# Second edge stage of a graph network: attributes in five rows, spread over the lanes by a matmul, and bucket numbers in PSUM

## Chip, cores and metric

One core of one Trainium2 chip runs the whole kernel. The metric is the device time of one execution in microseconds, the median of several runs. Smaller is better.

## What is computed

Two graph layers over 6250 nodes of 160 features (64 scalars and 32 vectors of 3) and 206250 edges, sorted by destination. The change lies in the second layer. Cut to its messages, with e0 the fourth attribute of an edge and e1 the first three:

```python
row, col = src, dst                   # edge_index
xj0, xj1 = split(h[col])              # features at the edge's `dst` end
m0, m1 = tp(xj0, xj1, e0, e1, ...)    # linear in (e1, e0): four attributes
d0, d1 = lin(xj0, xj1, lm0, lm1)      # no attribute: a fifth factor of 1
msgs = merge(m0 + d0, m1 + d1)
agg = segment_sum(msgs, row, num_segments=N)
```

As the messages are linear in the attributes, the kernel first makes five products for each node (a row of 5 x 160 in a table Y) and then, for each edge, the sum of the five by its four attributes and 1.

## The kernel before

The program runs in stages: input nodes, a first edge stage (`windows` and `messages_by_window`, about 239 to 2315 us), middle nodes, the second edge stage (`second_by_window`, about 2645 to 4770 us), sums, and node updates. The edges lie in 404 groups of 4 tiles of 128; two groups are a half (202 of them), two halves one turn of the loop.

In the second edge stage, because the edges are sorted by destination, a group's 512 edges touch at most 25 nodes in a row. So one group needs 125 rows of Y (25 nodes by 5 products), on 125 lanes (`YW`), and its messages are four matmuls with a matrix `OH` of 125 lanes by 512 edges: where the lane's node is the edge's node, the attribute that belongs to the lane, else 0. The engines do this:

- SyncE loads, per half, two `YW`, the node numbers of the edges within the window (`rel`, one row sent to all 128 lanes) and the attributes (`attr`, the five rows sent to 25 lanes each). It waits until the messages of the half before the last are done (L1064). The buffers of `rel`, `attr` and `YW` are double.
- VectorE, L1189: `OH = (rel == node) * attr`, 512 elements on each lane. L1173: `BIN`, for each edge a one-hot row of its source bucket (100 buckets of 64 nodes), by comparing `bins` (0 to 99 on each lane) with `bucket`. L1182: the product `HIT` of `BIN` with running counts `pR` from TensorE, in two halves of a group. L1196 to L1205: a reduction and three small steps that make the row number of each edge in its bucket (`places`).
- TensorE: matmuls that count edges before an edge in its bucket (`ranks`, L1129 and L1131; `totals`, L1137 and L1138) and the messages (L1147, four per group, each listed as two since fp32 goes in two passes).
- ScalarE, L1113 and L1114: the messages from PSUM into a ring `MS` of four buffers, with the lane number behind them. It waits until the scatter of the group four before has landed.
- GpSimd (POOL), L1091: four indirect DMAs per group that write each edge's message to its bucket's row in a table M. It waits for `MS` and for the row numbers.

The order on each engine is written by hand in `each(now, earlier)`. On VectorE it is the comparison of this group, the first product of the group before, the one-hots of this group, the second product of the group before, and its row numbers. On TensorE it is the totals and second ranks of the group before, then the first ranks and the messages of this group. The one-hots of a group wait for `rel` and `attr` (L1186, L1187) and for the messages two groups earlier.

Of the kernel before, what the change touches and what calls it, by code (L numbers as in the profile page):

```python
# [4 lines left out]
FP32 = mybir.dt.float32  # L5
I32 = mybir.dt.int32
BF16 = mybir.dt.bfloat16
ALU = mybir.AluOpType
# [3 lines left out]
P = 128  # L12
# [7 lines left out]
BUCKETS = 100  # L20
# [985 lines left out]
def second_by_window(nc, io, scratch, BAD, bucket, slot, lane):  # L1006


    with ExitStack() as ctx:
# [2 lines left out]
        sems = lambda n, c: [sem(f"{n}{k}") for k in range(c)]  # L1012
        bases = sb("e2_bases", [1, GROUPS], I32)
        rel = sb("e2_rel", [P, 2, 2, GT * P])
        attr = sb("e2_attr", [P, 2, 2, GT * P])
        YW = sb("e2_yw", [P, 2, 2, D])
        OH = sb("e2_oh", [P, 2, GT * P])
        MS = sb("e2_ms", [P, RING, GT, MW])
# [10 lines left out]
        most = sb("e2_most", [1, 1])  # L1029
        pM = [ctx.enter_context(nc.psum_tensor(f"e2_pM{k}", [P, 2, 512], FP32)) for k in range(2)]  # L1030
        pR = ctx.enter_context(nc.psum_tensor("e2_pR", [P, 2, BUCKETS], FP32))
        pairs = lambda bank, width: bank[:, :, 0:2 * width].rearrange("p b (t d) -> p b t d", t=2)
        c_in, bases_in, spare_set, bins_set, attr_zeroed = (
            sem("e2_c_in"), sem("e2_bases_in"), sem("e2_spare_set"), sem("e2_bins_set"), sem("e2_attr_zeroed"))
        rel_in, attr_in, yw_in = (sems(f"e2_{n}_in", 2) for n in ("rel", "attr", "yw"))
        oh_ready, m_done, ms_ready = sem("e2_oh_ready"), sem("e2_m_done"), sem("e2_ms_ready")
        tri_set, bin_ready, r_done, counted = sem("e2_tri_set"), sem("e2_bin"), sem("e2_r_done"), sem("e2_counted")
# [10 lines left out]
        def groups(eng, each):  # L1048

            def body(i):  # L1050
                for j in range(4):
                    q = 4 * i + j
                    earlier = None if isinstance(q, int) and q < 1 else (q - 1, i if j else i - 1, (j - 1) % 4 // 2, (j - 1) % 2)
                    each((q, i, j // 2, j % 2), earlier)

            iterate(eng, EIT, body)
            each(None, (GROUPS - 1, EIT - 1, 1, 1))

        @blk.sync
        def _(sp):  # L1060
            def half(i, k):
                h = 2 * i + k

                wait_from(sp, m_done, 2 * h - 2)  # L1064
                for g in range(2):
                    start = sp.value_load(bases[0:1, bass.ds(2 * h + g, 1)], min_val=0, max_val=NPAD)
                    sp.dma_start(YW[:, k, g, :], y_lanes[bass.ds(start * 5, P), :]).then_inc(yw_in[k], 16)
                sp.dma_start(rel[:, k, :, :].rearrange("p g e -> p (g e)"),
                             scratch["rel_row"][bass.ds(h, 1), :].to_broadcast([P, HT * P])).then_inc(rel_in[k], 16)
                sp.dma_start(attr[0:5 * REACH, k, :, :].rearrange("p g e -> p (g e)"),  # L1070
                             io["attr_row"][bass.ds(h, 1), :, :].to_broadcast([REACH, 5, HT * P])).then_inc(attr_in[k], 16)

            def run():
                sp.dma_start(bases[:, :], io["dst_first"]).then_inc(bases_in, 16)
                sp.dma_start(node[:, :], io["node"]).then_inc(c_in, 16)
                sp.dma_start(before_lane[:, :], io["below"]).then_inc(c_in, 16)
                sp.wait_ge(bases_in, 16)
                sp.wait_ge(attr_zeroed, 1)
                iterate(sp, EIT, lambda i: [half(i, k) for k in range(2)])

            fast(sp, run)

        @blk.gpsimd
        def _(pool):
            def scatter(q, i, k, g):
                j = 2 * k + g
                pool.wait_ge(ms_ready, q + 1)
                pool.wait_ge(rows_ready, q + 1)
                settle(pool, turns)
                for t in range(GT):  # L1090
                    nc.gpsimd.indirect_dma_start(  # L1091
                        scratch["M"], bass.IndirectOffsetOnAxis(ap=rows[:, j, t:t + 1], axis=0), MS[:, j, t, :], None).then_inc(sent[j], 16)

            def run():
                nc.gpsimd.memset(attr[:, :, :, :], 0.0).then_inc(attr_zeroed, 1)
                nc.gpsimd.iota(spare[:, :], [[0, 1]], base=BUCKETS * CAPACITY, channel_multiplier=1,
                               allow_small_or_imprecise_dtypes=True).then_inc(spare_set, 1)
                nc.gpsimd.iota(bins[:, :], [[1, BUCKETS]], base=0, channel_multiplier=0,
                               allow_small_or_imprecise_dtypes=True).then_inc(bins_set, 1)
                groups(pool, lambda now, earlier: scatter(*now) if now else None)  # L1100
                for j in range(RING):
                    pool.wait_ge(sent[j], 16 * GT * EIT)

            fast(pool, run)
# [13 lines left out]
        @blk.tensor  # L1118
        def _(pe):
            both_tiles = pR[:, :, :].rearrange("p t b -> p (t b)")  # L1120

            def pair(g, half):
                return BIN[:, g, 2 * half:2 * half + 2, :].rearrange("p t b -> p (t b)")

            def ranks(q, g, half):

                if half == 0:
                    pe.wait_ge(bin_ready, q + 1)
                nc.tensor.matmul(both_tiles, below[:, :], pair(g, half), start=isinstance(q, int) and q + half == 0, stop=True,  # L1129
                                 skip_group_check=True)  # L1130
                nc.tensor.matmul(pR[:, 1, :], ones[:, :], BIN[:, g, 2 * half, :], start=False, stop=True,  # L1131
                                 skip_group_check=True).then_inc(r_done, 1)

            def totals(q, g, half):

                pe.wait_ge(hit_ready, 2 * q + half + 1)
                nc.tensor.matmul(both_tiles, rest[:, :], pair(g, half), start=False, stop=True, skip_group_check=True)  # L1137
                nc.tensor.matmul(pR[:, 0, :], ones[:, :], BIN[:, g, 2 * half + 1, :], start=False, stop=True,  # L1138
                                 skip_group_check=True).then_inc(counted, 1)

            def messages(q, i, k, g):
                if g == 0:
                    pe.wait_ge(yw_in[k], 16 * 2 * (i + 1))
                pe.wait_ge(oh_ready, q + 1)
                wait_from(pe, ms_ready, q - 1)
                for t in range(GT):
                    last = nc.tensor.matmul(pM[g][:, t // 2, D * (t % 2):D * (t % 2) + D], OH[:, g, P * t:P * t + P],  # L1147
                                            YW[:, k, g, :], start=True, stop=True)
                last.then_inc(m_done, 1)

            def each(now, earlier):
                if earlier:
                    q, _, _, g = earlier
                    totals(q, g, 0)
                    ranks(q, g, 1)
                    totals(q, g, 1)
                if now:
                    q, i, k, g = now
                    ranks(q, g, 0)
                    messages(q, i, k, g)  # L1160

            def run():
                pe.wait_ge(tri_set, 3)
                groups(pe, each)

            fast(pe, run)

        @blk.vector
        def _(dve):
            def bins_of(q, i, k, g):  # L1170

                wait_from(dve, counted, 2 * q - 2)
                nc.vector.tensor_tensor(BIN[:, g, :, :], bins[:, :].unsqueeze(1).to_broadcast([P, GT, BUCKETS]),  # L1173
                                        bucket[:, bass.ds(GT * q, GT)].unsqueeze(2).to_broadcast([P, GT, BUCKETS]),
                                        ALU.is_equal).then_inc(bin_ready, 1)

# [7 lines left out]
            def onehots(q, i, k, g):  # L1184
                if g == 0:
                    dve.wait_ge(rel_in[k], 16 * (i + 1))  # L1186
                    dve.wait_ge(attr_in[k], 16 * (i + 1))  # L1187
                wait_from(dve, m_done, q - 1)
                nc.vector.scalar_tensor_tensor(OH[:, g, :], rel[:, k, g, :], node[:, :], attr[:, k, g, :], ALU.is_equal,  # L1189
                                               ALU.mult).then_inc(oh_ready, 1)  # L1190

            def places(q, i, k, g):
# [24 lines left out]

            def run():
                nc.vector.memset(ones[:, :], 1.0).then_inc(tri_set, 1)
                dve.wait_ge(c_in, 32)  # L1220
                nc.vector.tensor_copy(below[:, :], before_lane[:, :]).then_inc(tri_set, 1)
                nc.vector.tensor_scalar(rest[:, :], before_lane[:, :], -1.0, 1.0, ALU.mult, ALU.add).then_inc(tri_set, 1)
                dve.wait_ge(spare_set, 1)
                dve.wait_ge(bins_set, 1)
                groups(dve, each)

                dve.wait_ge(counted, 2 * GROUPS)
# [656 lines left out]
def layout(x, src, dst, edge_attr_4, edge_attr_64, node_vec1, **w):  # L1884
# [55 lines left out]
    f["carry_lane"] = (8192.0 * (lane // WIN) + lane % WIN).astype(np.float32)  # L1940
    f["carry_col"] = np.broadcast_to(f["carry_lane"].T, (P, P)).copy()
    f["fold"] = (lane // 4 == np.arange(V)[None, :]).astype(np.float32)
    f["both"] = (lane % S == np.arange(S)[None, :]).astype(np.float32)
    f["eye"] = np.eye(96, dtype=np.float32)
    return f
# [18 lines left out]
```

## Time and profile before

| | us |
|---|---|
| runs | 5972.2, 5982.05, 5981.98; median 5981.98 |
| the profiled execution | 5981.25 |
| its span, first to last instruction | 5979.1 |
| second edge stage, first to last scatter start | 2666.5 to 4767.8 |

In the rows below times are microseconds, and the mean of one instruction is in nanoseconds where a column says so. "Idle before" is the time that an engine stood still ahead of an instruction, with the releaser that ended it; "issue" means that the profile shows nothing that it waited for. PE is TensorE, DVE VectorE, ACT ScalarE, POOL GpSimd, SP SyncE; PEclk is TensorE's granted clock as a share of 2.4 GHz. L1189 is line 1189 of the kernel before.

### The profile page before, as it was taken

The numbers are of one execution on the slowest core, as the hardware profiler recorded it, in microseconds if no ns is written. First come the engines' busy times: TensorE is split into PE (matmuls) and PEld (weight loads), VectorE is DVE, ScalarE is ACT, GpSimd is POOL, SyncE is SP. The second block draws the span as 40 slices with busy tenths as digits, with TensorE's granted clock in tenths as the row PEclk, the third lists the DMA queues.
The fourth block names the chain that finished last, engine by engine and source line by source line (L and its number), as shares of the span: only waits on it lengthen the run. The fifth ranks groups of instructions, "written<-read, shape, count | busy, mean of one in ns | idle before, by whom it ended". The sixth has DMA issues, their size and how long they took to land. (4 is left out here: it accounts for less than half of the span.)

```text
span 5979.1 us, 107336 instructions
## 1 busy us (share of the span) xinstructions
PE 4055.1 (68%) x30886; PEld 2473.2 (41%) x30886; DVE 3760.4 (63%) x10102; ACT 775.3 (13%) x2216; POOL 3597.1 (60%) x3384
## 2 busy tenths in 40 slices
PE   7388877777788776974444445544445377698998
PEld 4144444444444444743333344433334377432322
DVE  6367777677767765545555555555555433389998
ACT  1011111111111112421111111111111100000000
POOL 0377777777777773017777777777777600164443
PEclk9999999999999997557778777778777799899999
DMA  4356555655555555345555565555555499898986
GB/s 169 108 178 189 179 179 179 190 180 179 187 183 181 182 186 158 123 144 181 181 179 179 181 182 179 176 178 181 180 178 179 154 424 422 319 313 298 302 295 232
DMA packets 517439, 1220.13 MB, mean 204 GB/s; under 512 B 111576, under 2 KB 299946, under 8 KB 491548
## 3 DMA queue, kind: packets, MB, share of 16 engines
q1 hardware_dynamic: 296164, 895.13, 43.9%
q0 software_dynamic: 158672, 282.68, 16.2%
q10 hardware_dynamic: 62514, 41.13, 2.3%
q8 instruction: 56, 0.92, 0.1%
q14 instruction: 33, 0.27, 0.0%
HBM read 841.85 MB, written 376.76 MB: 204 GB/s over the span
## 5 line engine op out<-in xcount | busy, mean ns | idle before, releaser
L1091 POOL DMA_INDIRECT m_table<-e_ms,e_rows x1616 | 1609.9, 996 | 511.8 <-issue 449.4
L523 POOL DMA_INDIRECT e_g<-h_table,e_src x1616 | 1580.0, 978 | 497.6 <-issue 476.1
L99 DVE TENSOR_TENSOR e_pr<-e_pW,e_g 128x128 f32<-128x128 f32 (+1 forms) x4848 | 1042.8, 292 | 592.6 <-DMA e_g<-h_table,e_src 464.5
L1137 PE MATMUL e_pR<-e_bin,e_rest 128*128 128x200 bf16 x808 | 241.9, 299 | 1066.3 <-DVE e_hit L1182 1064.5
L602 PE MATMUL e_pW<-e_fc,e_hid 128*128 128x448 f32 x1616 | 754.0, 594 | 0.0
L1147 PE MATMUL e_pM<-e_yw,e_oh 128*128 128x160 f32 x3232 | 675.6, 364 | 11.9 <-DVE e_oh L1189 11.9
L1505 POOL TENSOR_TENSOR u_z<-u_rep,u_a 128x1344 f32<-128x1344 f32 x112 | 380.8, 3400 | 400.3 <-PE u_pU L1602 283.6
L1137 PEld LDWEIGHTS e_pR<-e_bin,e_rest 128*128 128x128 bf16 x808 | 83.5, 103 | 1240.9 <-DVE e_hit L1182 1238.3
L1147 PEld LDWEIGHTS e_pM<-e_yw,e_oh 128*128 128x128 f32 x3232 | 584.1, 237 | 14.8 <-issue 12.2
L615 PE MATMUL e_pS<-e_pr,e_st 128*32 128x160 f32 x12928 | 538.1, 306 | 14.4 <-DVE e_pr L99 13.9
L615 PEld LDWEIGHTS e_pS<-e_pr,e_st 128*32 128x32 f32 x12928 | 379.5, 111 | 335.3 <-issue 239.1
L1113 ACT ACTIVATE e_ms<-e_pM 128x640 f32<-128x640 f32 x404 | 284.6, 704 | 1789.1 <-DMA m_table<-e_ms,e_rows 1395.2
L593 PE MATMUL e_pH<-e_es,e_fc 128*128 128x512 f32 x404 | 261.2, 733 | 366.0 <-DMA e_es<-in_es 362.4
L1189 DVE SCALAR_TENSOR_TENSOR e_oh<-e_rel,e_node,e_attr 128x512 f32<-128x512 f32 x404 | 301.1, 745 | 271.5 <-issue 259.2
L602 PEld LDWEIGHTS e_pW<-e_fc,e_hid 128*128 128x128 f32 x1616 | 326.9, 209 | 296.0 <-issue 281.3
L1599 PE MATMUL u_pU<-u_z,u_w 128*64 128x448 f32 x1568 | 368.1, 556 | 56.6 <-DVE u_zc L1533 54.3
L1205 DVE TENSOR_SCALAR e_rows<-e_place,e_spare 128x4 int32<-128x4 f32 x404 | 101.6, 251 | 465.8 <-DMA m_table<-e_ms,e_rows 444.9
L1527 DVE TENSOR_TENSOR u_z<-u_rep,u_a 128x1792 f32<-128x1792 f32 x112 | 366.8, 3275 | 39.8 <-DMA u_rep<-a_table 18.4
L1303 PE MATMUL n_pS<-n_mb,n_oh 128*64 128x160 f32 x3724 | 280.8, 311 | 116.3 <-DVE n_oh L1284 116.3
L1182 DVE TENSOR_TENSOR e_hit<-e_pR,e_bin 128x200 f32<-128x200 f32 x808 | 290.1, 359 | 46.2 <-PE e_pR L1131 42.1
L1303 PEld LDWEIGHTS n_pS<-n_mb,n_oh 128*64 128x64 f32 x3724 | 263.5, 142 | 132.1 <-DVE n_oh L1284 87.8
L1284 DVE TENSOR_TENSOR n_oh<-n_mb,n_lanes 128x1216 f32<-128x1216 f32 x98 | 139.7, 1426 | 264.5 <-DMA n_mb<-m_table 264.5
(182 smaller groups left out, 5157.0 us busy)
## 6 DMA issues: line engine op xcount, KB each, us to landing
m_table<-e_zero SPq DMA_DIRECT2D x100, 1529.5 KB
n_mb<-m_table SPq DMA_DIRECT2D x98, 1529.5 KB
e_rel<-rel_row SPq DMA_DIRECT2D x202, 512.0 KB
e_attr<-in_attr_row SPq DMA_DIRECT2D x202, 500.0 KB
u_rep<-x_table SPq DMA_DIRECT2D x112, 672.0 KB
u_rep<-a_table SPq DMA_DIRECT2D x112, 672.0 KB
e_es<-in_es SPq DMA_DIRECT2D x202, 256.0 KB
u_rep<-x_table SPq DMA_DIRECT2D x112, 448.0 KB
```

Of the source, the lines that this page charges most:

```text
L99: mult = lambda o, a, b: nc.vector.tensor_tensor(o, a, b, ALU.mult)
L523: nc.gpsimd.indirect_dma_start(G[:, 2 * k + g, t, :], None, scratch["H0"], bass.IndirectOffsetOnAxis(ap=src[:, k, tile:tile + 1], axis=0)) ...
L602: nc.tensor.matmul(pW[pair][:, :], hid[:, k, P * pair:P * pair + P], fc2[:, :], start=True, stop=True).then_inc(w_done, 1)
L615: last = nc.tensor.matmul(pS[g][WIN * c:WIN * c + WIN, :], ST[:, k, GT * g + t, c, :], taken(pr, c), start=(t == 0), stop=False, skip_grou ...
L1091: nc.gpsimd.indirect_dma_start(scratch["M"], bass.IndirectOffsetOnAxis(ap=rows[:, j, t:t + 1], axis=0), MS[:, j, t, :], None).then_inc(sen ...
L1137: nc.tensor.matmul(both_tiles, rest[:, :], pair(g, half), start=False, stop=True, skip_group_check=True)
L1147: last = nc.tensor.matmul(pM[g][:, t // 2, D * (t % 2):D * (t % 2) + D], OH[:, g, P * t:P * t + P], YW[:, k, g, :], start=True, stop=True)
L1189: nc.vector.scalar_tensor_tensor(OH[:, g, :], rel[:, k, g, :], node[:, :], attr[:, k, g, :], ALU.is_equal, ALU.mult).then_inc(oh_ready, 1)
L1303: last = nc.tensor.matmul(pS[n % 2][HALF * b:HALF * b + HALF, :], OH[:, n % 2, b, q, :], MB[:, n % SLOTS, b, q, 0:D], start=(q == 0), stop ...
L1505: nc.gpsimd.tensor_tensor(Z1[:, n % 2, :, :], REP[:, n % RING, 0:3, :], A1[:, hb, :, :], ALU.mult).then_inc(z1_ready, 1)
L1527: nc.vector.tensor_tensor(Z0[:, k, :, :].rearrange("p (j v) n -> p j v n", j=2), rep[:, 6:8, :].unsqueeze(2).to_broadcast([P, 2, 2, B]), A ...
L1599: nc.tensor.matmul(pU0[half, :], w, z, start=(j < 2), stop=(j >= 7 * QS - 2), skip_group_check=True)
```

## The change

The attributes of a half are loaded once, into five lanes, not 125. A constant matrix `spread` (5 x 128, loaded at the start) is multiplied with them by TensorE, one 128 x 512 matmul per group, so that each of the 125 lanes has its attribute in PSUM (`pA`, two banks). The one-hots read `pA` in place of the SBUF tile, and wait for it (`a_done`) in place of the load. The matmul waits until the one-hots two groups earlier, which read the same bank, are done, and stands first in TensorE's order of a group. The bucket numbers 0 to 99 are copied once into a bank of PSUM (`pN`), and the comparison of L1173 reads them there. GpSimd's clearing of `attr`, and SyncE's wait for it, go.

```diff
-        attr = sb("e2_attr", [P, 2, 2, GT * P])
+        attr = sb("e2_attr", [5, 2, 2, GT * P])
+        spread = sb("e2_spread", [5, P])
...
+        pA = [ctx.enter_context(nc.psum_tensor(f"e2_pA{k}", [P, GT * P], FP32)) for k in range(2)]
+        pN = ctx.enter_context(nc.psum_tensor("e2_pN", [P, BUCKETS], FP32))
...
-                sp.dma_start(attr[0:5 * REACH, k, :, :].rearrange("p g e -> p (g e)"),
-                             io["attr_row"][bass.ds(h, 1), :, :].to_broadcast([REACH, 5, HT * P])).then_inc(attr_in[k], 16)
+                sp.dma_start(attr[:, k, :, :].rearrange("p g e -> p (g e)"),
+                             io["attr_row"][bass.ds(h, 1), :, :].rearrange("o c e -> (o c) e")).then_inc(attr_in[k], 16)
...
-                sp.wait_ge(attr_zeroed, 1)
+                sp.dma_start(spread[:, :], io["spread"]).then_inc(c_in, 16)
...
-                nc.gpsimd.memset(attr[:, :, :, :], 0.0).then_inc(attr_zeroed, 1)
...
+            def attributes(q, i, k, g):
+                if g == 0:
+                    pe.wait_ge(attr_in[k], 16 * (i + 1))
+                wait_from(pe, oh_ready, q - 1)
+                nc.tensor.matmul(pA[g][:, :], spread[:, :], attr[:, k, g, :], start=True, stop=True).then_inc(a_done, 1)
...
             def each(now, earlier):
+                if now:
+                    attributes(*now)
                 if earlier:
                     q, _, _, g = earlier
                     totals(q, g, 0)
...
             def run():
+                pe.wait_ge(c_in, 48)
                 pe.wait_ge(tri_set, 3)
...
-                nc.vector.tensor_tensor(BIN[:, g, :, :], bins[:, :].unsqueeze(1).to_broadcast([P, GT, BUCKETS]),
+                nc.vector.tensor_tensor(BIN[:, g, :, :], pN[:, :].unsqueeze(1).to_broadcast([P, GT, BUCKETS]),
...
-                    dve.wait_ge(attr_in[k], 16 * (i + 1))
+                dve.wait_ge(a_done, q + 1)
                 wait_from(dve, m_done, q - 1)
-                nc.vector.scalar_tensor_tensor(OH[:, g, :], rel[:, k, g, :], node[:, :], attr[:, k, g, :], ALU.is_equal,
+                nc.vector.scalar_tensor_tensor(OH[:, g, :], rel[:, k, g, :], node[:, :], pA[g][:, :], ALU.is_equal,
                                                ALU.mult).then_inc(oh_ready, 1)
...
-                dve.wait_ge(c_in, 32)
+                dve.wait_ge(c_in, 48)
...
+                nc.vector.tensor_copy(pN[:, :], bins[:, :]).then_inc(bins_set, 1)
+                dve.wait_ge(bins_set, 2)
                 groups(dve, each)
...
+    f["spread"] = np.ascontiguousarray(((lane % 5 == np.arange(5)[None, :]) & (lane < 5 * REACH)).astype(np.float32).T)
```

## Rows read from the trace of the kernel before

**Rows 1.** The page's busy table: busy us, share of the span, instructions.

```profile
PE 4055.1 (68%) x30886; PEld 2473.2 (41%) x30886; DVE 3760.4 (63%) x10102; ACT 775.3 (13%) x2216; POOL 3597.1 (60%) x3384
```

**Rows 2.** Busy time by window, the second of four alike; the first line names the columns.

```profile
core 0: us, PE busy (x) PEld busy (x) DVE busy (x) ACT busy (x) POOL busy (x), PEclk, DMA share, GB/s
...
2700.00:3200.00 500.00, 237.21 (x1553) 194.43 (x1554) 289.26 (x779) 77.77 (x194) 383.10 (x384) 0.77 0.59 180
```

**Rows 3.** The scatter's line: ns min/median/max, then idle before it (us, times).

```profile
L1091 POOL DMA_INDIRECT m_table<-e_ms,e_rows x1616: 956/961/1493, 2666.5 to 4767.8; - x180
...
  issue: 449.4, 1474
  ACT e_ms L1114: 33.5, 110
  DVE e_rows L1205: 28.6, 31
...
L1091 POOL DMA_INDIRECT m_table<-e_ms,e_rows x1616 | 1609.9, 996 | 511.8 <-issue 449.4 <-ACT e_ms L1114 33.5 <-DVE e_rows L1205 28.6
```

**Rows 4.** Timeline, scatters with the VectorE instruction running: start us, duration us.

```profile
2666.28 0.74 DVE L1189 SCALAR_TENSOR_TENSOR e_oh<-e_rel,e_node,e_attr 128x512 f32<-128x512 f32 x1
...
2666.52 1.38 POOL L1091 DMA_INDIRECT m_table<-e_ms,e_rows  x1 [19.42 <-DVE e_rows L1205]
...
2688.88 0.58 DVE L1173 TENSOR_TENSOR e_bin<-e_bins,bucket_kept 128x400 bf16<-128x400 f32 x1
...
2688.98 1.31 POOL L1091 DMA_INDIRECT m_table<-e_ms,e_rows  x1 [0.30 <-DVE e_rows L1205]
...
3507.85 0.37 DVE L1182 TENSOR_TENSOR e_hit<-e_pR,e_bin 128x200 f32<-128x200 f32 x1
3508.05 0.96 POOL L1091 DMA_INDIRECT m_table<-e_ms,e_rows  x1 [0.30 <-issue]
...
4730.12 0.75 DVE L1189 SCALAR_TENSOR_TENSOR e_oh<-e_rel,e_node,e_attr 128x512 f32<-128x512 f32 x1 [0.78 <-issue]
4730.43 1.27 POOL L1091 DMA_INDIRECT m_table<-e_ms,e_rows  x1 [0.30 <-issue]
```

**Rows 5.** Groups by line and shape, VectorE: busy us, mean ns, idle before.

```profile
L1182 DVE TENSOR_TENSOR e_hit<-e_pR,e_bin 128x200 f32<-128x200 f32 x808 | 290.1, 359 | 46.2 <-PE e_pR L1131 42.1
L1173 DVE TENSOR_TENSOR e_bin<-e_bins,bucket_kept 128x400 bf16<-128x400 f32 x404 | 233.7, 578 | 38.1 <-issue 36.0
```

**Rows 6.** First edge stage: the gather's line (ns), products by shape (us, ns).

```profile
L523 POOL DMA_INDIRECT e_g<-h_table,e_src x1616: 942/947/1999, 239.2 to 2310.4; - x180
...
L99 DVE TENSOR_TENSOR e_pr<-e_pW,e_g 128x192 f32<-128x192 f32 x1616 | 494.2, 347 | 0.0
...
L99 DVE TENSOR_TENSOR e_pr<-e_pW,e_g 128x64 f32<-128x64 f32 x808 | 172.4, 213 | 0.0
```

**Rows 7.** Timeline, one-hots to messages: at the half clock, then at the full.

```profile
3506.99 0.74 DVE L1189 SCALAR_TENSOR_TENSOR e_oh<-e_rel,e_node,e_attr 128x512 f32<-128x512 f32 x1
...
3508.75 2.39 PE L1147 MATMUL e_pM<-e_yw,e_oh 128*128 128x160 f32 x8
...
3513.93 0.74 DVE L1189 SCALAR_TENSOR_TENSOR e_oh<-e_rel,e_node,e_attr 128x512 f32<-128x512 f32 x1
...
3515.28 1.32 PE L1147 MATMUL e_pM<-e_yw,e_oh 128*128 128x160 f32 x8
```

**Rows 8.** Timeline of TensorE, first edge stage: a 128x512 fp32 matmul (two passes).

```profile
964.84 2.07 PE L593 MATMUL e_pH<-e_es,e_fc 128*128 128x512 f32 x2 [2.19 <-DMA e_es<-in_es]
...
1508.90 1.12 PE L593 MATMUL e_pH<-e_es,e_fc 128*128 128x512 f32 x2
```

**Rows 9.** Waits of the stage: us in total, times, longest us.

```profile
DVE e_oh L1189 <- issue: 259.2, 79, 8.4
```

**Rows 10.** Timeline, the start of the stage.

```profile
2649.80 0.97 SPq L1070 DMA_DIRECT2D e_attr<-in_attr_row  x1
...
2660.08 0.75 DVE L1189 SCALAR_TENSOR_TENSOR e_oh<-e_rel,e_node,e_attr 128x512 f32<-128x512 f32 x1 [11.57 <-DMA e_attr<-in_attr_row]
```

More of the change, by code:

```diff
@@ L1031, in second_by_window @@
         pR = ctx.enter_context(nc.psum_tensor("e2_pR", [P, 2, BUCKETS], FP32))
+        pA = [ctx.enter_context(nc.psum_tensor(f"e2_pA{k}", [P, GT * P], FP32)) for k in range(2)]
+        pN = ctx.enter_context(nc.psum_tensor("e2_pN", [P, BUCKETS], FP32))
         pairs = lambda bank, width: bank[:, :, 0:2 * width].rearrange("p b (t d) -> p b t d", t=2)
-        c_in, bases_in, spare_set, bins_set, attr_zeroed = (
-            sem("e2_c_in"), sem("e2_bases_in"), sem("e2_spare_set"), sem("e2_bins_set"), sem("e2_attr_zeroed"))
+        c_in, bases_in, spare_set, bins_set, a_done = (
+            sem("e2_c_in"), sem("e2_bases_in"), sem("e2_spare_set"), sem("e2_bins_set"), sem("e2_a_done"))
         rel_in, attr_in, yw_in = (sems(f"e2_{n}_in", 2) for n in ("rel", "attr", "yw"))
```

## The prediction

> **What bounds the kernel now.** I read the busy table first: no engine is busy for more than 68% of the whole span [rows 1], so each stage has its own limit, and the change touches one stage only, the second edge stage (2645 to 4770 us). The windows of that stage are alike: in 500 us GpSimd (POOL) is busy for 383 us, VectorE for 289, TensorE for 237 at a granted clock of 0.77, ScalarE for 78 [rows 2]. POOL's one kind of work there is the scatter of L1091, 1616 times, from 2666.5 to 4767.8 us. Its busy time is 1609.9 us, a mean of 996 ns, but its median is 961 ns [rows 3]. The reader should next look at what POOL waits for. The 1474 gaps called "issue" hold 449.4 us, 0.305 us each; the 110 put down to ScalarE hold 33.5 us, again 0.305 each; of the 28.6 us put down to VectorE 19.4 are the one wait before the first scatter [rows 3, 4], and the other 30 are 0.31 us each. So every gap is the same fixed step from one scatter to the next, whatever released it, and POOL never waits for data once it has begun. The stage is as long as POOL's own chain: 1616 x (0.996 + 0.305) = 2102 us. Everything else there (VectorE's, TensorE's, the loads) matters only through what it does to POOL.
>
> What it does shows in the timeline. The first scatter begins at 2666.52, 0.24 us into a one-hot of L1189, and takes 1.38 us; one at 2688.98 begins 0.10 us into a bucket comparison of L1173 and takes 1.31; one at 3508.05 begins inside the product of L1182 and takes 0.96 [rows 4]. I compared all 1616 starts with VectorE's instructions: 213 scatters took over 1.0 us (the first and the last of them are in rows 4), and all 213 began while L1189 (152 of them, 1.24 us in the mean) or L1173 (61, 1.20 us) ran. So the scatter seems to be held while such an instruction runs, if it comes second; each was held for what was left of it, not for all of it. L1189 and L1173 are the two wide instructions that read two tensors from SBUF. L1182 reads one from PSUM and one from SBUF, has 808 runs and 290 us [rows 5], and holds nothing; nor does the reduction. The first edge stage says the same: its products with one factor in PSUM (L99) keep VectorE busy for 667 us in two of their shapes alone, and its 1616 gathers still have a median of 947 ns, 5 over their minimum [rows 6].
>
> **The sum.** Without the holds the 1616 scatters take 1616 x 0.961 = 1553.0 us, against 1609.9: **56.9 us** less [rows 3]. By cause: 152 x (1.24 - 0.96) is about 42 us for the one-hots, 61 x (1.20 - 0.96) about 14.5 for the comparisons. The gaps stay 0.305.
>
> **The change part by part.**
> (1) L1173 takes its bucket numbers from PSUM (pN), the operand order of L1182: PSUM first, SBUF second. Its 14.5 us of holds go. (2) L1189 takes the attribute from PSUM (pA), as the second tensor, behind rel in SBUF. Its 42 us go if the order of the two makes no difference, which no row of before shows; the bounds are 0 and 42, and I take 42, since L1182 and L99, the nearest rows, show no hold at all.
>
> The Trainium skill has a sentence on each side here, both in "SBUF — State Buffer", Who interferes with whom. One says that a VectorE instruction with two SBUF inputs contends with a GpSimd instruction that reads SBUF; rows 4 agree. The other infers that tensor_tensor takes only the read interface while descriptor generation needs the write interface, so that such an instruction would not stall these scatters and nothing would be gained; the 1.31 us under L1173 speaks against it [rows 4].
>
> (3) VectorE's own durations. L99 with a PSUM factor takes 213 ns for 64 elements and 347 for 192, 1.05 ns each [rows 6]; carried on to 400 elements that is 565, and L1173, all SBUF, measures 578 [rows 5]. So a PSUM operand costs between nothing and perhaps 0.1 us; VectorE has 42% of the stage free [rows 2], which covers it. Uncovered it would be at most 404 x 0.1 = 40 us.
>
> (4) A matmul pair per group for pA (128 x 512, fp32, two passes). The same shape in the first stage is 1.12 us at the full clock and 2.07 at half [rows 8]; 404 times, 450 to 840 us of TensorE, beside POOL. What it may not do is lengthen the loop that feeds POOL. The new wait a_done stands ahead of L1189; queued behind it on VectorE are the second product, the reduction and the row numbers of the group before, for which POOL waits. And the pair stands on TensorE behind the messages of the group before, so one-hots can no longer run beside those. The loop is now one-hot, totals and ranks, messages, next pair, next one-hot. From one-hot start to the end of the messages it takes 3513.93 to 3516.60, 2.67 us, at the full clock and 3506.99 to 3511.14, 4.15, at half [rows 7]; with the pair 3.79 and 6.22 us. POOL needs a group each 4 x (0.961 + 0.305) = 5.06 us. At a clock of 0.77 some 46% of the time is at half (1.2 GHz), and the mean loop is 1 / (0.54/3.79 + 0.46/6.22) = 4.62 us: still under 5.06, the ring of four message buffers evens out the rest, and more work for TensorE should rather raise the clock than lower it. I take 0, with up to 10 us of scattered POOL waits for the range.
>
> (5) The attribute load shrinks from 125 lanes to 5 rows, 500 KB to 20 KB per half, half of the stage's loads. 259.2 us of VectorE's waits stood ahead of one-hots, in 79 places of up to 8.4 us, for such loads [rows 9]. None of it reached POOL, so it is worth nothing by itself; it gives back slack which (4) uses.
>
> (6) The start. The first one-hot begins at 2660.08, after 11.57 us of waiting, on the attributes issued at 2649.80 [rows 10]. With half of the bytes I estimate 5 us less; the first pair adds 2.07 ahead of it (cold clock), and the second pair another 2.07 between it and the row numbers on which the first scatter waits (6.44 us after the one-hot now). The dropped memset of POOL and the added small load of spread cost under 0.5. Net **-1 us**, from -5 to +4. The copy into pN is one instruction ahead of the loop.
>
> Sum: the profiled execution took 5981.25 us (span 5979.1, 2.15 around it), 0.7 under the median 5981.98. 5981.98 - 56.9 - 1 = **5924 us**.
>
> **The rivals.**
> *A, the loop of (4) becomes the bound (slower).* Place: TensorE between the messages of one group and the one-hot of the next. It decides from the point where the half clock holds for over 64% of the stage, a mean clock of 0.68: there 1 / (0.36/3.79 + 0.64/6.22) = 5.06. At a clock of 0.60 (80% at half) the loop is 5.51 us and the stage 404 x 0.45 = 182 us longer than forecast: **6106 us**. For it: half of the stage is at the half clock now, and the trace shows falls after idle time. Against it: a loop that is late leaves TensorE few idle gaps. 7%.
> *B, the one-hots still hold POOL.* They keep one SBUF tensor, plus the SBUF column node, in the other order. Then only L1173's 14.5 go: **5967 us**. 8%.
> *C, no hold goes*, because it comes from something else in these two instructions than where their operands lie, their width for one: 5981.98 - 1 = **5981 us**. Against it L1182 and L99, of which there are more. 3%. The second sentence of the Trainium skill named above would give this case's time too.
> *D, POOL is held no more but waits here and there* at boundaries of halves, where its row numbers come last: 20 us of waits, **5944 us**. 9%.
>
> **How the numbers follow.** Forecast 72%, 5915 to 5934 by the bounds of (6) and 10 us of waits. The runs of before spread over 10 us, so a difference of under 0.2% (12 us) is about what can't be told from none. The range 5914 to 5968 takes in the forecast, D and B, 89% less some of their own spread. Faster by over 0.2% (under 5970): the forecast, D and 5 of B's 8%, 0.86. Within 0.2%: C and the rest of B, 0.06. Slower: A, and 1% for a costlier form of (3), 0.08.
>
> **What would show it.** In the profile after, L1091 keeps a median of 961 ns and its mean falls to about that, with busy time near 1553 us; no scatter under L1173 or L1189 is over 1.0 us; all gaps are 0.305 us. If scatters of 1.2 us remain under L1189 alone, it is B; under both, C. If POOL's gaps grow beyond 0.305 and name ScalarE or VectorE, it is D or A, and A shows a new wait of L1189 on pA as the longest of VectorE and TensorE at a clock under 0.68. L1189 and L1173 should keep 0.74 and 0.58 us within 0.1. What would make it wrong altogether is a hold from another place, such as the PSUM reads themselves or the pair of matmuls, that lengthens the scatters of which 961 ns is the floor.

## The result and the profile after

| | before | after |
|---|---|---|
| median of four runs each, us | 5982.0 | 5922.0 |
| the profiled execution, us | 5981.25 | 5923.07 |
| its span, us | 5979.1 | 5920.9 |
| second edge stage, first to last scatter start, us | 2101.3 | 2051.5 |
| POOL busy with these scatters, us | 1609.9 | 1555.0 |

The ratio is 0.990, with a 95% interval of 0.988 to 0.992: 60 us less. The spans differ by 58.2 us. Of these 49.8 lie between the first and the last scatter of the second edge stage, 2.8 in the start of that stage, and 5.6 before and behind it, where nothing was changed.

The page's busy table (busy us, share of the span, instructions), to be read beside [rows 1]: over the whole span POOL's time fell from 3597 to 3540 us, and TensorE's rose by 758.

```profile
PE 4813.0 (81%) x31694; PEld 2750.0 (46%) x31694; DVE 3771.8 (64%) x10103; ACT 775.3 (13%) x2216; POOL 3539.9 (60%) x3383
```

Then, against [rows 3], the scatter's line, now L1094 (ns min/median/max), and its group (busy us, mean ns, idle before it and what ended it):

```profile
L1094 POOL DMA_INDIRECT m_table<-e_ms,e_rows x1616: 957/963/1008, 2661.5 to 4713.0; - x180
```

```profile
L1094 POOL DMA_INDIRECT m_table<-e_ms,e_rows x1616 | 1555.0, 962 | 515.9 <-issue 471.6 <-DVE e_rows L1216 27.2 <-ACT e_ms L1116 16.8
```

The longest scatter takes 1.008 us where it was 1.493, and the mean stands on the median. The gaps, without the 18.4 us before the first scatter, are 515.9 - 18.4 = 497.5 us; before they were 492.3. The timeline shows scatters that begin under the two instructions and are not held, against [rows 4]:

```profile
2956.44 0.57 DVE L1184 TENSOR_TENSOR e_bin<-e_pN,bucket_kept 128x400 bf16<-128x400 f32 x1 [0.17 <-issue]
2956.61 0.96 POOL L1094 DMA_INDIRECT m_table<-e_ms,e_rows  x1 [0.31 <-issue]
...
2958.67 0.75 DVE L1200 SCALAR_TENSOR_TENSOR e_oh<-e_rel,e_node,e_pA 128x512 f32<-128x512 f32 x1 [1.38 <-PE e_pA L1147]
2959.14 0.96 POOL L1094 DMA_INDIRECT m_table<-e_ms,e_rows  x1 [0.30 <-issue]
```

The one-hot (now L1200) and the comparison (now L1184) keep their durations, as their groups show against [rows 5] and the one-hots of [rows 7]: 

```profile
L1200 DVE SCALAR_TENSOR_TENSOR e_oh<-e_rel,e_node,e_pA 128x512 f32<-128x512 f32 x404 | 301.9, 747 | 683.5 <-PE e_pA L1147 680.2 <-issue 3.1
...
L1184 DVE TENSOR_TENSOR e_bin<-e_pN,bucket_kept 128x400 bf16<-128x400 f32 x404 | 232.1, 574 | 35.3 <-issue 34.6
```

What did not stay is the picture of the other engines. The window that answers to [rows 2], columns as there, and two of the stage's waits (us in total, times, longest):

```profile
2700.00:3200.00 500.00, 437.35 (x1783) 272.18 (x1782) 297.44 (x792) 78.71 (x199) 377.77 (x394) 0.67 0.45 135
```

```profile
ACT e_ms L1115 <- PE e_pM L1155: 1172.0, 279, 20.4
DVE e_oh L1200 <- PE e_pA L1147: 680.2, 402, 6.1
```

TensorE is busy for 437 of 500 us, at a granted clock of 0.67 where it was 0.77. VectorE waits for the new matmul in 402 of the 404 groups, and ScalarE now waits mostly for TensorE's messages; in the kernel before it was for landed scatters:

```profile
ACT e_ms L1113 <- DMA m_table<-e_ms,e_rows: 1395.2, 313, 10.3
```

POOL alone sees next to nothing of it yet: its gaps grew by 5 us.

### The profile page after: what moved, and what is told of

Its sections match the earlier page's. It is cut to its first block and busy times, and to the rows that moved or that the text cites. A ratio compares the mean times of both kernels' runs of the same rounds, so it can differ in the third digit from the quotient of the medians.

```text
span 5920.9 us, 109854 instructions
## 1 busy us (share of the span) xinstructions
PE 4813.0 (81%) x31694; PEld 2750.0 (46%) x31694; DVE 3771.8 (64%) x10103; ACT 775.3 (13%) x2216; POOL 3539.9 (60%) x3383
## 5 line engine op out<-in xcount | busy, mean ns | idle before, releaser
L1094 POOL DMA_INDIRECT m_table<-e_ms,e_rows x1616 | 1555.0, 962 | 515.9 <-issue 471.6
L1155 PE MATMUL e_pM<-e_yw,e_oh 128*128 128x160 f32 x3232 | 826.7, 424 | 0.6 <-DVE e_oh L1200 0.6
L1200 DVE SCALAR_TENSOR_TENSOR e_oh<-e_rel,e_node,e_pA 128x512 f32<-128x512 f32 x404 | 301.9, 747 | 683.5 <-PE e_pA L1147 680.2
L1155 PEld LDWEIGHTS e_pM<-e_yw,e_oh 128*128 128x128 f32 x3232 | 708.1, 280 | 6.7 <-issue 0.9
L1147 PE MATMUL e_pA<-e_attr,e_spread 5*128 5x512 f32 x808 | 638.1, 879 | 15.4 <-DMA e_attr<-in_attr_row 15.4
L551 ACT ACTIVATE e_w<-e_pS 128x160 f32<-128x160 f32 x404 | 122.9, 304 | 1337.8 <-DMA t_table<-e_w 1163.6
## 6 DMA issues: line engine op xcount, KB each, us to landing
m_table<-e_zero SPq DMA_DIRECT2D x100, 1529.5 KB
n_mb<-m_table SPq DMA_DIRECT2D x98, 1529.5 KB
```

Source lines behind the costliest of these rows:

```text
L1094: nc.gpsimd.indirect_dma_start(scratch["M"], bass.IndirectOffsetOnAxis(ap=rows[:, j, t:t + 1], axis=0), MS[:, j, t, :], None).then_inc(sen ...
L1147: nc.tensor.matmul(pA[g][:, :], spread[:, :], attr[:, k, g, :], start=True, stop=True).then_inc(a_done, 1)
```

## The experiments

From profile to profile the stage between the two edge stages (last gather to first scatter), which no kernel here changes, took 294 to 356 us, at a mean granted TensorE clock of 0.66 to 0.51; the times of whole kernels move with it by some 60 us. So the experiments are read by the length of the second edge stage, from the first to the last scatter of the profiled execution (2101.3 before, 2051.5 and, in a second profile, 2046.6 after), and by POOL's busy time in it. The ratios to the kernel before hold the changes of that middle stage too.

### Each half of the change alone

The first kernel has only `pN`:

```diff
-nc.vector.tensor_tensor(BIN[:, g, :, :], bins[:, :]...
+nc.vector.tensor_tensor(BIN[:, g, :, :], pN[:, :]...
```

> The kernel before with one part of the change alone: the bucket numbers in PSUM (pN); attributes and one-hots as before. Theory (a scatter is held while a VectorE instruction that reads two SBUF tensors runs): the 61 long scatters under the comparisons go, the 152 under the one-hots stay, so POOL's busy time in this line falls from 1609.9 by some 14 to about 1596 us and the kernel from 5982 to about 5968. Rival (the holds have nothing to do with where the operands lie): 1610 and 5982. Rival (the gain of the change came from lighter loads, not from the operands): 1610 and 5982 too.

Measured: POOL busy 1584.4 us, stage 2088.3, 13 us less than before. That is the 14 us of the theory only by luck: the busy time fell by 25.5 us, and 15 longer gaps, of up to 2.6 us, gave 12 us back. Against the kernel before it is 0.993 (0.990 to 0.996), more than the stage explains, since the middle stage of this profile took 308 us. The group of the scatter, and a held and a free scatter in the timeline:

```profile
L1092 POOL DMA_INDIRECT m_table<-e_ms,e_rows x1616 | 1584.4, 980 | 523.7 <-issue 468.0 <-DVE e_rows L1206 34.3 <-ACT e_ms L1115 21.0
```

```profile
2669.72 0.74 DVE L1190 SCALAR_TENSOR_TENSOR e_oh<-e_rel,e_node,e_attr 128x512 f32<-128x512 f32 x1
2670.22 1.08 POOL L1092 DMA_INDIRECT m_table<-e_ms,e_rows  x1 [0.30 <-issue]
...
2672.83 0.57 DVE L1174 TENSOR_TENSOR e_bin<-e_pN,bucket_kept 128x400 bf16<-128x400 f32 x1
2672.86 0.96 POOL L1092 DMA_INDIRECT m_table<-e_ms,e_rows  x1 [0.30 <-issue]
```

143 scatters still take over 1.0 us, every one of them under the one-hot (L1190) and none under the comparison, which now reads PSUM. The second kernel is the changed one with the comparison put back to `bins` in SBUF.

> The changed kernel with the other part alone: attributes spread by TensorE into PSUM, the comparison of L1184 reading the bucket numbers from SBUF again. Theory: no scatter is held under the one-hots, those under the comparisons are held, POOL's busy time in this line rises from 1555 by some 15 (the 61 of before) to about 1570 us and the kernel from 5922 to about 5937. Rival (the lighter load does it): 1555 and 5922.

Measured: POOL busy 1568.8 us, stage 2060.7, against the kernel before 0.993 (0.990 to 0.995).

```profile
2735.88 0.75 DVE L1200 SCALAR_TENSOR_TENSOR e_oh<-e_rel,e_node,e_pA 128x512 f32<-128x512 f32 x1 [1.60 <-PE e_pA L1147]
2736.41 0.96 POOL L1094 DMA_INDIRECT m_table<-e_ms,e_rows  x1 [0.30 <-issue]
...
2834.32 0.57 DVE L1184 TENSOR_TENSOR e_bin<-e_bins,bucket_kept 128x400 bf16<-128x400 f32 x1 [0.37 <-issue]
2834.56 1.17 POOL L1094 DMA_INDIRECT m_table<-e_ms,e_rows  x1 [0.30 <-issue]
```

The scatter at 2736.41 begins 0.53 us into a one-hot with its second tensor in PSUM and is free; the one at 2834.56 begins under a comparison from SBUF and is held. 93 are over 1.0 us, 92 of them under comparisons; the other is the first of all, at 1.007. Of 126 scatters that began with over 0.2 us of a one-hot left none took over 0.964. So each operand frees its own instruction and not the other: rivals B and C are out. The halves add up to more than the whole (25.5 and 41.1 of 54.9 us of busy time), because in the first kernel the one-hots hold less than before: 143 scatters of 1.19 us in the mean, some 33 us of holds where there were 42. A scatter that is not held shifts all later ones against VectorE, which is the likely reason.

### How long a hold lasts

The kernel before with its two instructions each cut into two of half the width:

```diff
-nc.vector.scalar_tensor_tensor(OH[:, g, :], rel[:, k, g, :], ...
+for b in range(2):
+    e = slice(2 * P * b, 2 * P * b + 2 * P)
+    last = nc.vector.scalar_tensor_tensor(OH[:, g, e], rel[:, k, g, e], ...
```

> The kernel before with its two suspect VectorE instructions each cut into two of half the width, operands still in SBUF; VectorE gets 404 times two more instructions, which its idle time covers. Theory (a scatter that comes during such an instruction waits for its end, so what it loses is the rest of that instruction, and that grows with the square of its length): half as long instructions hold about 0.6 of what they held, POOL's busy time in this line falls from 1610 by about 20 to 1590 us and no scatter takes over 1.25 us. Rival (while VectorE reads two SBUF tensors POOL runs at a lower rate, or the hold lasts until VectorE pauses): about 1610 again, longest scatters near 1.4 us.

Measured: the longest scatter 1.232 us, POOL busy 1586.1, stage 2077.8, against the kernel before 0.996 (0.994 to 0.999).

```profile
L1091 POOL DMA_INDIRECT m_table<-e_ms,e_rows x1616: 955/960/1232, 2661.3 to 4739.2; - x180
```

23.8 us go without any operand being moved, so a hold is the rest of the one instruction that runs. The trace of before agrees: the scatter at 4730.43 began with 0.44 us of its one-hot left and lost 1.27 - 0.96 = 0.31 [rows 4]; the one at 2688.98 had 0.48 left and lost 0.35. It loses the rest less 0.13 us, and so do the others: in 212 of the 213 the rest is 0.12 to 0.13 us more than the loss, in one 0.08.

### The load

Two kernels put the old load of 500 KB per half back beside the small one, into a tile that nothing reads. In the first the spread matmul waits for both:

```diff
+sp.dma_start(wide[0:5 * REACH, k, :, :]..., io["attr_row"]...to_broadcast([REACH, 5, HT * P])).then_inc(attr_in[k], 16)
...
-    pe.wait_ge(attr_in[k], 16 * (i + 1))
+    pe.wait_ge(attr_in[k], 32 * (i + 1))
```

> The changed kernel with the old attribute load of 500 KB per half put back beside the small one, into a tile that nothing reads; the spread matmul waits for both loads. Theory (the operands do it): POOL's busy time stays at 1555 us and the kernel within 8 us of 5922, a little of it lost in starved groups since the loads land later. Rival (the DMA traffic of the load held the scatters): POOL's busy time goes back towards 1610 and the kernel to 5960 to 5980.

Measured: 1.055 of the kernel before (1.048 to 1.061), stage 2439.3 us. No scatter is over 1.004 us, but POOL starves:

```profile
L1097 POOL DMA_INDIRECT m_table<-e_ms,e_rows x1616 | 1549.8, 959 | 914.8 <-issue 888.1 <-DVE e_rows L1219 24.9 <-ACT e_ms L1119 1.5
```

The traffic does not hold scatters, as the theory had it, but "within 8 us" was wrong by 380. In the second kernel SyncE alone waits for the wide load, one turn later:

> The changed kernel with the old load of 500 KB per half put back, as in the run with the load kept, but TensorE does not wait for it: SyncE alone does, one turn later. Theory W (the 388 us that the kept load cost came from the wait for it, which stood in the loop ahead of the spread matmul): the stage is back at about 2051 us and the kernel near 5920. Theory C (they came from contention: the node numbers and rows of Y land later beside 500 KB more): the stage stays at 2300 to 2440 us.

Measured: stage 2047.5 us, 0.991 of the kernel before (0.988 to 0.995), at 185 GB/s. The same window of the two, columns as in [rows 2], the waited load first:

```profile
3200.00:3700.00 500.00, 389.87 (x1477) 242.60 (x1476) 245.69 (x656) 65.64 (x164) 316.19 (x331) 0.63 0.51 154
```

```profile
3200.00:3700.00 500.00, 436.36 (x1781) 271.32 (x1780) 297.46 (x792) 78.58 (x197) 378.06 (x395) 0.67 0.60 185
```

So 480 KB less per half are worth nothing as traffic. What counts is that the load for which TensorE waits is the small one. In the first kernel TensorE stands idle ahead of the pair until the wide load has landed, as two of its waits show (2700 to 5000 us; TensorE and its weight load, us in total, times, longest):

```profile
PE e_pA L1150 <- DMA e_wide<-in_attr_row: 273.8, 109, 7.0
...
PEld e_pA L1150 <- DMA e_wide<-in_attr_row: 150.8, 59, 7.4
```

The larger of the two is 274 us in 109 of the 202 halves, the greater part of the 388 us.

### How near TensorE's loop is to POOL

Four kernels vary TensorE's part of the changed one. The spread matmul twice per group:

> The changed kernel with the spread matmul done twice per group, the same result written again: one cost doubled, 1.12 us more per group at the full clock, 2.07 at half. The loop that feeds POOL becomes 4.9 us at the full clock and 8.3 at half. Theory I (the clock of the stage stays near 0.67, two thirds of the time at half): the loop takes 1 / (0.33/4.9 + 0.67/8.3) = 6.7 us a group against POOL's 5.06, and the kernel is near 6590. Theory II (a loop that is late keeps TensorE busy and the clock full): 4.9 us, POOL stays the bound, 5922 to 5930. Anything between tells the share of the half clock that a busier TensorE gets.

A quarter more, its first 128 columns made twice:

```diff
+nc.tensor.matmul(pA[g][:, 0:P], spread[:, :], attr[:, k, g, 0:P], start=True, stop=True)
 nc.tensor.matmul(pA[g][:, :], spread[:, :], attr[:, k, g, :], start=True, stop=True).then_inc(a_done, 1)
```

> The changed kernel with a quarter more of the new work on TensorE: the first 128 columns of the spread matmul are made twice, some 0.3 us per group at the full clock and 0.55 at half. Theory N (TensorE's loop stands right at POOL's 5.06 us, with nothing in hand): the loop becomes about 4.1 and 6.65 us, 5.4 to 5.5 at the clock seen, POOL starves, and the second edge stage lengthens from 2051 by 140 to 170 us, the kernel to 6060 to 6090. Theory M (the loop has a margin, or the clock rises to make one): the stage stays within 15 us of 2051.

Half of it, 256 columns:

> The changed kernel with half of the new work on TensorE: the spread matmul makes 256 of the 512 columns, so that two of a group's four tiles get an attribute of zero (part of the computation is left out). Theory (POOL is the bound of the changed stage): the loop is over 0.5 us shorter, ScalarE waits for landed scatters again and not for TensorE, POOL starves nowhere, and the stage takes 1616 times 1.266, 2046 us, only 5 less than with the whole spread. Rival (TensorE's loop is the bound of the changed stage): the stage is shorter by tens of microseconds, with POOL's gaps or scatters below those of the changed kernel.

And the same work in another order, ahead of the messages of the group before:

```diff
+                ranks(q, g, 0)
+                if not last:
+                    attributes(q + 1, ...)
+                messages(q, i, k, g)
```

> The changed kernel with one thing moved: TensorE makes the spread matmul of a group ahead of the messages of the group before, not behind them, so that VectorE's one-hots can run beside those messages again and the wait a_done falls out of the loop. Theory (POOL is the bound, TensorE's loop just under it): the stage shortens by the 5 us that POOL starved, to 2046, and the kernel is the same within 0.2%. The loop is by the rows of before 0.1 us shorter at the full clock and 0.05 at half, since it is TensorE's own work. Rival (the new wait costs more than that and sets the clock low): the mean clock of the stage rises from 0.68 to 0.77 and VectorE's wait for the matmul, 680 us, goes.

Measured, with TensorE's busy share and clock in the window 3200 to 3700 us, and POOL's gaps summed over consecutive scatters:

| kernel | TensorE busy | granted clock | stage, us | POOL's gaps over 0.305 each, us | against before |
|---|---|---|---|---|---|
| half the spread | 74% | 0.72 | 2041.8 | 0 | 0.990 (0.985 to 0.995) |
| the change | 87% | 0.68 | 2051.5, 2046.6 | 5, 5 | 0.990 (0.988 to 0.992), 0.991 (0.988 to 0.994) |
| pair early | 79% | 0.73 | 2178.6 | 137 | 1.012 (1.008 to 1.016) |
| a quarter more | 91% | 0.56 | 2442.3 | 401 | 1.059 (1.054 to 1.063) |
| two pairs | 91% | 0.62 | 2754.2 | 710 | 1.109 (1.104 to 1.114) |

The rows for busy time and clock, in the order of a quarter more, two pairs, pair early:

```profile
3200.00:3700.00 500.00, 453.19 (x1654) 292.36 (x1655) 247.66 (x661) 66.51 (x166) 317.54 (x332) 0.56 0.37 113
```

```profile
3200.00:3700.00 500.00, 453.93 (x1471) 267.29 (x1468) 219.79 (x588) 58.50 (x146) 280.78 (x293) 0.62 0.33 100
```

```profile
3200.00:3700.00 500.00, 397.00 (x1663) 248.85 (x1664) 283.57 (x744) 73.97 (x186) 356.55 (x372) 0.73 0.42 127
```

Half of the new work brings POOL no more than the whole: 2041.8 us is POOL's chain, 1550.7 of scatters and 1615 gaps of 0.305, less the last scatter's own 0.96 us, and in this kernel ScalarE waits for landed scatters again (1573.7 us, 370 times). So POOL is the bound of the changed stage. But a quarter more of it costs 391 us. That was expected at 140 to 170, from the clock of 0.68; the clock fell to 0.56 as well, and at that the loop's two lengths (4.1 and 6.65 us) give 1 / (0.12/4.1 + 0.88/6.65) = 6.2 us a group, where 2442.3 / 404 = 6.05 was measured. Two pairs took 6627 us where theory I had 6590, and 2754.2 / 404 = 6.8 us a group where it had 6.7. Theory II is out, but the closeness to theory I is in part luck: the clock was 0.62 and not 0.67, which alone would have made it 7.1 us, and at the half clock its one-hots are 7.8 us apart (the median of 31) and not 8.3.

Moving the pair ahead was expected to save 5 us and cost 127. In its trace (2700 to 4600 us) TensorE's weight load for the pair waits for the small attribute load 114 times, and VectorE's products wait for counts that now stand behind the pair and the messages:

```profile
DVE e_hit L1202 <- PE e_pR L1133: 473.3, 308, 2.2
...
PEld e_pA L1147 <- DMA e_attr<-in_attr_row: 231.4, 114, 3.3
```

At the head of a half the pair asks for the next load one group sooner, and everything behind it on TensorE waits, the messages of the group before included. Which of the two waits costs more was not separated.

### The same cure in the first edge stage

There `nodes` (SBUF) is compared with `rel` (SBUF) at L656, and the result (SBUF) multiplied by the attributes (SBUF) at L660. Node numbers and result move into the free bank of PSUM:

```diff
-EQ = sb("e1_eq", [P, 2, HT, WIN])
+pE = pb("e1_pE", [P, 512])
+EQ = pE[:, 0:HT * WIN].rearrange("p (t w) -> p t w", t=HT)
+pNodes = pE[:, HT * WIN:HT * WIN + WIN]
```

> The changed kernel, and in the first edge stage the same cure: node numbers and the equality tile move into the one free bank of PSUM, so that the comparison and the product behind it read one SBUF tensor each. Theory: the gathers of that stage lose their holds, POOL's busy time in L523 falls from 1580 to 1616 times 0.947, some 1531 us, the stage by 48 us, and the kernel from 5922 to about 5873. Rival (the long gathers there, up to 2.0 us, come from the gather itself): 1580 and 5922.

Measured: 0.981 of the kernel before (0.978 to 0.985). Against [rows 6], the gather's line and its group:

```profile
L525 POOL DMA_INDIRECT e_g<-h_table,e_src x1616: 940/946/1030, 238.8 to 2268.4; - x180
```

```profile
L525 POOL DMA_INDIRECT e_g<-h_table,e_src x1616 | 1529.5, 946 | 506.4 <-issue 455.5 <-DVE e_pr L99 34.9 <-DMA e_src<-in_src_col 16.0
```

The longest gather falls from 1.999 to 1.030 us, the busy time from 1580.0 to 1529.5, the stage from 2071 to 2030 us. Of the 12 gathers still over 1.0 us 11 began under another instruction, L656 of this kernel, which reads one tensor and two columns of scalars from SBUF:

```profile
623.79 0.59 DVE L656 TENSOR_SCALAR e_cy<-e_cy_col,delta_kept,e_cy_lane 128x128 f32<-128x128 f32 x2
624.17 1.03 POOL L525 DMA_INDIRECT e_g<-h_table,e_src  x1 [0.30 <-DVE e_pr L99]
```

The first row joins two such instructions. The gather had 0.21 us of the second left and lost 0.08, the same rest less 0.13 us. So two tensors in SBUF are not the only form that holds; why this one does was not tried.

Then both on one chip, beside each other:

> The changed kernel itself, beside the three others of this chip. Its second edge stage takes 2046 to 2055 us with POOL busy for 1551 to 1556; against the kernel before the ratio is 0.990.

> The kernel with the cure in both edge stages, beside the changed kernel on one chip. Expected by the earlier profile: first stage 2030 us against 2071, second 2047 to 2052 in both, so 0.993 of the changed kernel's time and 0.983 of the time before.

Measured: medians of 5904 for the change and 5854 us for the cure in both stages; first stages of 2071.3 and 2019.9 us, second of 2046.6 and 2047.2; against before 0.991 (0.988 to 0.994) and 0.983 (0.978 to 0.988). The intervals of the two touch, but the first stage is 51 us shorter in the profile, with 6 gathers over 1.0 us left where 152 were. It is the fastest kernel of this case.

## Why the prediction was right, and where it was not

The forecast was 5924 us, the median came out at 5922. Step by step:

- **The holds** (1) and (2): 56.9 us forecast, 54.9 measured in POOL's busy time. The median scatter is 963 ns in this profile where 961 was taken, which is 3 us of 1616 scatters; in the second profile it is 960. That the order of the operands made no difference, the part that no row had shown, is settled by the kernel with the attributes alone. (The last of the 213 long scatters begins at 4738.39, not at the 4730.43 of [rows 4]; nothing rests on it.) Of the two sentences of "SBUF — State Buffer", Who interferes with whom, the Trainium skill's first one holds here and its inference about tensor_tensor does not: the comparison is a tensor_tensor, and its holds left with its second SBUF operand and came back with it.
- **VectorE's durations** (3): nothing forecast, 745 to 747 and 578 to 574 ns measured. Right.
- **TensorE's loop** (4): 0 to 10 us forecast, 5.2 measured, in a handful of gaps early in the stage. The two lengths were right: the one-hots at 2664.47 and 2670.53 us are 6.06 apart at the half clock, against 6.22; the shortest in the profile, at the full clock, are 3.76 apart, against 3.79. So was the deciding point, a clock of 0.68. The step that failed is the sentence that more work for TensorE should rather raise the clock. It fell from 0.77 to 0.68, to the very point from which rival A decides, and to 0.56 with a quarter more of the work. The loop, forecast at 4.62 us, stands there at the 5.06 that POOL asks for. The change came out as forecast because that step had a margin of one clock's fall and no more: that the fall ended there is luck as far as the runs show, and 7% for A were too few, since no row of before showed what this loop's clock does under more work. The sign that was to tell A, a wait of the one-hots on pA as the longest at a clock under 0.68, came too (680.2 us, 0.67), with POOL's gaps only 5 us longer, so by itself it does not tell A from the forecast.
- **The load** (5): worth nothing by itself, as forecast (2047.5 us with it put back unwaited). But it does not only "give back slack": with the wait for 500 KB in front of the matmul the stage is 388 us longer, so the small load is a condition of the rest. That the 259.2 us of [rows 9] were waits for loads is not in that row, which names "issue"; the 274 us for which TensorE waited for the wide load make it likely, no more.
- **The start** (6): the first one-hot was forecast 5 us sooner without the added pair, so 2.9 with it, and the first scatter 1 us sooner in all; measured from POOL's first instruction of the stage (2645.03 before, 2642.86 after), the one-hot comes 5.0 us sooner with the pair ahead of it, and the scatter 2.8. The load lands some 2 us earlier than forecast.

```profile
2664.47 0.75 DVE L1200 SCALAR_TENSOR_TENSOR e_oh<-e_rel,e_node,e_pA 128x512 f32<-128x512 f32 x1 [3.10 <-issue]
...
2670.53 0.75 DVE L1200 SCALAR_TENSOR_TENSOR e_oh<-e_rel,e_node,e_pA 128x512 f32<-128x512 f32 x1 [3.03 <-PE e_pA L1147]
```

The sum is then -54.9 + 5.2 - 2.8 = -52.5 of the 58.2 us between the spans; the other 5.6 lie in stages that are the same in both. By its own terms the change gave about 5929 us; that the median met the forecast within 2 us is luck, the mechanism is not.

## What to carry to other kernels

Where an engine's instructions have one median and a long tail, find what runs at the start of each long one: here 213 of 1616 named two instructions, and instructions of the same engine with one operand in PSUM were the control. When a cure moves work to an engine that seems half idle, work out that engine's loop at both of its clocks and compare it with the step that the bound engine needs; if the mean only fits at the present clock, count a fall of the clock as likely, not as remote. And a load is judged by who waits for it: 500 KB that nobody waits for cost nothing, and the same 500 KB in front of a matmul cost 388 us.

## What the runs showed of the hardware

- A scatter or gather that POOL issues while VectorE runs an instruction with two tensors in SBUF ends later by the rest of that instruction less 0.13 us. With one of the two in PSUM, first or second, it is not held at all (198 scatters began early enough under the new one-hot, the longest took 0.978 us), and neither the column of scalars from SBUF in that one-hot nor instructions of 4 elements with two SBUF tensors lengthened any (the longest under these took 0.972 us; by the rule they could have cost 0.07 at most).
- The first edge stage shows one more form that holds: an instruction of 128 x 128 elements with one tensor and two columns of scalars in SBUF (11 of the 12 gathers over 1.0 us that were left there).
- The hold goes one way. In the kernel before 315 one-hots began while a scatter ran; the longest took 0.753 us, where the median is 0.743.
- TensorE's granted clock differed with its part of the loop: 0.77 at 47% busy (before), 0.72 at 74% (half the spread), 0.68 at 87% (the change), 0.56 and 0.62 at 91% (a quarter more, two pairs). The work per group alone does not give it: with the work of the change it was also 0.73 at 79% (pair early) and 0.63 at 78% (the wide load waited for), and a busy share itself grows when the clock falls. In all of these TensorE stood still for about half a microsecond and more in each group, ahead of the totals. What sets the level was not tried.
